# B spread two states ahead instead of three, z inside the state loop, and the prefix reordered, in a Mamba and mixture-of-experts kernel

**Trace summary.** How to read it: one execution, slowest core, us unless ns; L and a number is a source line. 1 busy time by engine, 2 the same in 40 slices (tenths; PEclk the granted TensorE clock), 3 DMA queues, 4 the chain that set the end, 5 groups by cost and what they waited for, 6 DMA issues and landing times.

```text
span 116.4 us, 1124 instructions; the slowest of 8 cores (113.6 to 116.4 us)
## 1 busy us (share of the span) xinstructions
PE 87.7 (75%) x245; PEld 38.7 (33%) x249; DVE 94.5 (81%) x153; ACT 72.2 (62%) x177; POOL 70.5 (61%) x99
## 2 busy tenths in 40 slices
PE   3999999998899599954699355773389994854930
PEld 2435344433543123312233011321047932212520
DVE  0364693858999999999999996997699999999520
ACT  1303409899999978999638179999200999940000
POOL 4070887544429989554979999999600566784000
PEclk9999599999999999999999999589755999999995
DMA  1697000014888000899996003600000000000020
GB/s 37 212 147 257 10 0 0 2 38 51 210 159 306 19 0 3 68 117 80 259 248 198 0 0 73 107 0 0 0 0 0 6 3 0 3 0 0 0 89 15
DMA packets 6071, 7.90 MB, mean 68 GB/s; under 512 B 2092, under 2 KB 3587, under 8 KB 6060
## 3 DMA queue, kind: packets, MB, share of 16 engines
q1 hardware_dynamic: 5752, 7.39, 30.5%
q10 hardware_dynamic: 308, 0.39, 1.1%
HBM read 7.47 MB, written 0.31 MB: 67 GB/s over the span
## 4 chain that ended last, share of the span: by engine, by line
PE 23%; DVE 23%; issue 23%; ACT 15%; POOL 12%; POOLq 0%; DVEq 0%
DVE bu L966 7%; DVE ring L985 7%; PE y L1167 6%; POOL hc L661 5%; PE bu L1083 5%; ACT ring L736 4%; PE bu L1041 4%; DVE w_decay L975 4%; ACT w_decay L720 3%; POOL w_input L584 3%; PE bu L1100 1%; ACT L766 1%; ACT L761 1%; ACT u L765 1%; POOL gates L605 1%
## 5 line engine op out<-in xcount | busy, mean ns | idle before, releaser
L661 POOL TENSOR_TENSOR hc<-ring,C_all 128x512 f32<-128x512 f32 x31 | 39.0, 1272 | 20.7 <-DVE ring L985 20.5
L1167 PE MATMUL y<-hc,early_s 128*128 128x512 f32 x64 | 35.6, 659 | 10.9 <-POOL hc L661 8.2
L985 DVE TENSOR_TENSOR_SCAN ring<-ring,w_decay,bu 128x512 f32<-128x512 f32 x32 | 39.4, 1257 | 0.0
L736 ACT ACTIVATE ring<-dt,early_s 128x512 f32<-128x512 f32 x32 | 20.7, 709 | 0.1
L966 DVE TENSOR_TENSOR bu<-dtu,spread 128x512 f32<-128x512 f32 x32 | 20.3, 679 | 0.0
L1167 PEld LDWEIGHTS y<-hc,early_s 128*128 128x128 f32 x64 | 12.5, 208 | 19.2 <-POOL hc L661 13.8
L729 ACT ACTIVATE w_input<-dt,early_s 128x76 f32<-128x76 f32 (+7 forms) x32 | 12.7, 398 | 8.2 <-DVE w_decay L975 8.2
L1056 PE MATMUL spread<-split_BC,pick 128*128 128x512 bf16 x12 | 4.9, 406 | 10.0 <-DVE bu L966 9.3
L975 DVE TENSOR_TENSOR_SCAN w_decay<-w_decay,w_input 128x228 f32<-128x228 f32 (+3 forms) x8 | 11.1, 1423 | 0.0
L720 ACT ACTIVATE w_decay<-dt,early_s 128x56 f32<-128x56 f32 (+7 forms) x32 | 10.2, 400 | 0.0
L1056 PEld LDWEIGHTS spread<-split_BC,pick 128*128 128x128 bf16 x16 | 1.5, 97 | 23.0 <-DVE bu L966 21.6
(11 more groups left out here) (178 smaller groups left out, 139.2 us busy)
## 6 DMA issues: line engine op xcount, KB each, us to landing
C_all<-BC_rows SPq DMA_DIRECT2D x8, 512.0 KB, 10.9
late_s<-late SPq DMA_DIRECT2D x1, 704.0 KB
B_near<-BC_rows SPq DMA_DIRECT2D x1, 392.0 KB, 9.9
B_deep<-BC_rows SPq DMA_DIRECT2D x1, 300.0 KB, 5.8
x_tok<-x SPq DMA_DIRECT2D x1, 256.0 KB, 5.1
out<-x_tok SPq DMA_DIRECT2D x2, 128.0 KB, 3.0
B_near<-BC_rows SPq DMA_DIRECT2D x1, 224.0 KB, 6.9
early_s<-early ACTq DMA_DIRECT2D x1, 192.0 KB, 4.3
```

Source lines behind the costliest of these rows:

```text
L661: pool.tensor_tensor(hc[:, k % HC_SLOTS, :], ring[:, k % RING, :], C_all[:, n % C_SLOTS, :], ALU.mult).then_inc(S["hc_done"], 1)
L736: act.activation(ring[:, k % RING, :], dt[:, h, OWN], ACT.Exp, scale=A[:, h * NS + s:h * NS + s + 1]).then_inc(S["dA_done"], 1)
L985: dve.tensor_tensor_scan(ring[:, k % RING, :], ring[:, k % RING, :], bu[h][:, :], enters, ALU.mult, ALU.add).then_inc(S["h_done"], 1)
L1167: pe.matmul(y[k % DC][:, :], ident, hc[:, k % HC_SLOTS, :], start=False, stop=False, skip_group_check=True).then_inc(S["hc_used"], 1)
```

**Old kernel.**

| what | before |
|---|---|
| median time | 118.47 us (118.24 to 119.67) |
| profiled execution | 118.38 us, span of its slowest core 116.4 us |
| VectorE busy | 94.5 us (81%) |
| TensorE busy | 87.7 us (75%), weight loads 38.7 us beside them |
| ScalarE busy | 72.2 us (62%) |
| GpSimd busy | 70.5 us (61%) |
| DMA queues | 30.5% and 1.1% of 16 engines' span |
| busy time by 40 slices, VectorE | `0364693858999999999999996997699999999520` |
| busy time by 40 slices, GpSimd | `4070887544429989554979999999600566784000` |

**Reference program.**

```python
xn = layernorm(x)
# Mamba branch, 256 channels, 16 states
u, z = split(xn @ W_in.T)
u = silu(causal_conv4(u) + conv_b)
dt_r, B, C = split(u @ W_x.T)               # 8, 16 and 16 columns
dt = softplus(dt_r @ W_dt.T + b_dt)
h[t] = exp(dt[t] * A) * h[t-1] + (dt[t] * u[t]) * B[t]   # for every channel and state
y = sum_over_states(h * C) + u * D
mamba = (y * silu(z)) @ W_out.T
# expert branch: 8 experts, the best 2 of each token, and a shared one
gate = normalised top 2 of sigmoid(xn @ gate_W) * route_scale
ffn = sum_e gate_e * (gelu(xn @ W1_e + b1) @ W2_e + b2_e) + gelu(xn @ Ws1 + bs1) @ Ws2 + bs2
out = x + mamba + ffn
```

**Modification.** The z products and their silu move from the prefix into the loop. B is spread two states ahead instead of three. The near inputs of the first group of states and the first state's B are spread by f32 products straight from `x_dbl`, without the split and without the trip through DRAM, and VectorE instead of GpSimd multiplies the former. GpSimd takes over the third split part and the norm of the deeper tiles, ScalarE a cast of expert rows. The deeper tiles' transposes, the split and the stages around them are put later, the convolution of the near tokens earlier; there are three warm-up products instead of five. The expert gates' products stand in front of a step's sum rather than behind the sum of the step before.

```diff
--- before.py
+++ after.py
@@ -73,9 +73,9 @@
 RING, HC_SLOTS, C_SLOTS, PAIR = 12, 8, 8, 2
-AHEAD = 3
+AHEAD = 2
 HALVES = 2
-WARM_UP = 5
+WARM_UP = 3
@@ -87,9 +87,9 @@
-NEAR_ITEMS = ["raw_near", "raw", "conv0", "z0", "z1", "x_dbl_near", "dt_near", "x_dbl", "dt0", "dt1"]
-PRE_ITEMS = ["conv1", "dt0", "ffn1", "ffn3", "gate1", "gate3"]
-POST_ITEMS = ["conv0", "x_dbl", "dt1", "ffn0", "ffn2", "shared", "gatesT", "gate0", "gate2"]
+NEAR_ITEMS = ["raw_near", "raw", "conv0", "x_dbl_near", "x_dbl", "dt_near", "dt0", "dt1", "B_near"]
+PRE_ITEMS = ["conv1", "z1", "dt0", "ffn1", "ffn3", "gate1", "gate3"]
+POST_ITEMS = ["conv0", "z0", "x_dbl", "dt1", "ffn0", "ffn2", "shared", "gatesT", "gate0", "gate2"]
@@ -105,9 +105,10 @@
-PE_AT = {'x_dbl': 2, 'dt0': 4, 'dt1': 4, 'ffn0': 7, 'ffn1': 8, 'ffn2': 10, 'ffn3': 10, 'shared': 10, 'gatesT': 14, 'gate0': 15, 'gate1': 15, 'gate2': 18, 'gate3': 19, 'experts': (21, 21, 21, 21), 'flag': 30}
-ACT_AT = {'window1': 5, 'logits': 4, 'silu': 5, 'x_dbl': 10, 'dt': 13, 'window2': 15, 'gelu': 17, 'gates': 18, 'gatesT': 19, 'window3': 20}
-DVE_AT = {'route': 5, 'dt': 13, 'asked': 29, 'gate': (17, 18, 20, 21)}
+PE_AT = {'z0': 1, 'z1': 1, 'x_dbl': 3, 'dt0': 4, 'dt1': 4, 'ffn0': 7, 'ffn1': 8, 'ffn2': 10, 'ffn3': 10, 'shared': 10, 'gatesT': 14, 'experts': (21, 21, 21, 21), 'flag': 30}
+ACT_AT = {'window1': 5, 'logits': 2, 'silu': 7, 'x_dbl': 10, 'dt': 13, 'window2': 15, 'gelu': 17, 'gates': 18, 'gatesT': 19, 'window3': 20}
+PE_FIRST = {'gate0': 16, 'gate1': 16, 'gate2': 19, 'gate3': 20}
+DVE_AT = {'route': 5, 'dt': 13, 'asked': 29, 'gate': (18, 18, 20, 21)}
...
@@ -497,7 +498,6 @@
-            spread_B_near(slice(0, len(GROUPS[0])), "B_near_in0")
@@ -507,7 +507,7 @@
             spread_C(0)
-            spread_B_near(slice(len(GROUPS[0]), NS - DEEP_STATES), "B_near_in1")
+            spread_B_near(slice(len(GROUPS[0]), NS - DEEP_STATES), "B_near_in")
@@ -528,10 +528,17 @@
             pool.memset(gates_c[:, :, :], 0.0).then_inc(S["zeroed"], 1)
+            pool.memset(one_col[:, :], 1.0).then_inc(S["zeroed"], 1)
...
             pool.memset(split_BC[:, :], 0.0).then_inc(S["split_zeroed"], 1)
-            pool.memset(one_col[:, :], 1.0).then_inc(S["zeroed"], 1)
+            for buf in (w_decay, w_input):
+                for g in GROUPS[:NEAR_GROUPS]:
+                    w = 1 + WIN[g[0]]
+                    pool.memset(buf[:, :, AT[g[0]]:AT[g[0]] + len(g) * w].rearrange("p h (s w) -> p h s w", w=w)[:, :, :, 0:1], 0.0).then_inc(S["consts"], 1)
+                for s in GROUPS[DEEP]:
+                    pool.memset(buf[:, :, AT[s]:AT[s] + 1], 0.0).then_inc(S["consts"], 1)
+            pool.memset(gates[:, :, NE:NE + 1], 1.0).then_inc(S["consts"], 1)
@@ -540,7 +547,6 @@
-            pool.wait_ge(S["consts"], 1)
@@ -555,21 +561,16 @@
-            for buf in (w_decay, w_input):
-                for g in GROUPS[:NEAR_GROUPS]:
-                    w = 1 + WIN[g[0]]
-                    pool.memset(buf[:, :, AT[g[0]]:AT[g[0]] + len(g) * w].rearrange("p h (s w) -> p h s w", w=w)[:, :, :, 0:1], 0.0).then_inc(S["consts"], 1)
-                for s in GROUPS[DEEP]:
-                    pool.memset(buf[:, :, AT[s]:AT[s] + 1], 0.0).then_inc(S["consts"], 1)
-            pool.memset(gates[:, :, NE:NE + 1], 1.0).then_inc(S["consts"], 1)
+            pool.wait_ge(S["rstd_done"], 3)
+            for n in DEEP_TILES:
+                pool.tensor_scalar(normed(n), x_tok[:, n, :], mv[:, n, 0:1], rstd[:, n:n + 1],
+                                   ALU.subtract, ALU.mult).then_inc(S["deep_normed"], 1)
             pool.iota(number[:, :, :], [[0, TT], [1, NE]], base=0, channel_multiplier=0).then_inc(S["consts"], 1)
+            pool.wait_ge(S["A_done"], 1)
+            pool.tensor_scalar(A, A, -1.0, None, ALU.mult).then_inc(S["A_done"], 1)
             pool.wait_ge(S["weights_in"], 16)
-            pool.wait_ge(S["chan_in"], 16)
...
                 pool.tensor_scalar(diag_D[:, h, :], ident, skip[:, h:h + 1], None, ALU.mult).then_inc(S["diag_done"], 1)
-            pool.wait_ge(S["A_done"], 1)
-            pool.tensor_scalar(A, A, -1.0, None, ALU.mult).then_inc(S["A_done"], 1)
@@ -631,9 +632,10 @@
                                    ALU.mult).then_inc(S["upper_conv_w_done"], 1)
-            pool.wait_ge(S["w_dtu_done"], 1)
-            pool.wait_ge(S["B_near_in0"], 16)
-            window_inputs(0)
+            pool.wait_ge(S["BC_mid"], 1)
+            pool.wait_ge(S["upper_conv_w_done"], KCONV)
+            pool.tensor_tensor(split_BC[LOW:P, :], rest_BC[LOW:P, :], split_BC[LOW:P, :], ALU.subtract).then_inc(S["BC_split"], 1)
+            pool.wait_ge(S["BC_split"], 1)
@@ -642,7 +644,7 @@
                     if k == POOL_AT["window%d" % g]:
-                        pool.wait_ge(S["B_near_in1"], 16)
+                        pool.wait_ge(S["B_near_in"], 16)
@@ -670,14 +672,14 @@
             act.preload_act_table_set("silu_and_others")
+            act.wait_ge(S["xT_done"], 1)
+            act.activation(xnT[:, 4 * P:6 * P], y[0][:, 0:2 * P], ACT.Copy).then_inc(S["xnT_done"], 1)
...
             act.activation(conv_w_all[:, KCONV * P:], pre_bank[:, :], ACT.Copy).then_inc(S["conv_w_copied"], 1)
@@ -686,15 +688,12 @@
             act.activation(u[:, 1, NEAR], convolved[:, NW:DC * NW], ACT.Silu, bias=conv_b[:, 1:2])
-            act.wait_ge(S["near_filled"], near("conv0"))
-            act.activation(u[:, 0, OWN], bu[0][:, :], ACT.Silu, bias=conv_b[:, 0:1]).then_inc(S["u_done"], 1)
...
             act.activation(u[:, 1, OWN], convolved[:, DC * NW:], ACT.Silu, bias=conv_b[:, 1:2]).then_inc(S["u_done"], 1)
-            for h in range(DC):
-                act.wait_ge(S["near_filled"], near("z%d" % h))
-                act.activation(zs[:, h, :], (post_bank, pre_bank)[h][:, :], ACT.Silu).then_inc(S["zs_done"], 1)
+            act.wait_ge(S["near_filled"], near("conv0"))
+            act.activation(u[:, 0, OWN], bu[0][:, :], ACT.Silu, bias=conv_b[:, 0:1]).then_inc(S["u_done"], 1)
@@ -705,14 +704,14 @@
-            softplus_log(soft_near[:, :, :], 1)
...
             act.wait_ge(S["split_zeroed"], 1)
-            act.activation(split_BC[MID:P, :], bu[0][MID:P, :], ACT.Copy).then_inc(S["BC_high"], 1)
-            act.wait_ge(S["x_dbl_done"], 2)
-            act.activation(split_BC[0:2 * NS, :], x_dbl[0:2 * NS, OWN], ACT.Copy).then_inc(S["BC_high"], 1)
+            act.activation(split_BC[MID:P, :], spread[0][MID:P, :], ACT.Copy).then_inc(S["BC_high"], 1)
+            softplus_log(soft_near[:, :, :], 1)
+            for h in range(DC):
+                softplus_log(soft[:, h, :], 2 + h)
             act.wait_ge(S["xT_done"], 4)
-            act.activation(xnT[:, 0:4 * P], spread[0][:, :], ACT.Copy).then_inc(S["deep_xnT_done"], 1)
+            act.activation(xnT[:, 0:4 * P], post_bank[:, :], ACT.Copy).then_inc(S["deep_xnT_done"], 1)
@@ -763,9 +762,15 @@
                     act.activation(u[:, h, DEEPER], bank[:, 0:DW], ACT.Silu, bias=conv_b[:, h:h + 1]).then_inc(drained, 1)
+                for h in range(DC):
+                    bank, filled, drained, n = place("z%d" % h)
+                    act.wait_ge(filled, n)
+                    act.activation(zs[:, h, :], bank[:, :], ACT.Silu).then_inc(drained, 1)
...
             def gelus():
+                act.wait_ge(S["late_in"], 16 * N_LATE)
+                act.activation(expert_bf[GP:GK, :], expert_rows, ACT.Copy).then_inc(S["expert_done"], 1)
@@ -788,15 +793,15 @@
             window_decays(0, 0)
-            act.wait_ge(S["BC_rest"], 1)
-            act.activation(split_BC[MID:P, :], rest_BC[MID:P, :], ACT.Copy).then_inc(S["BC_mid"], 1)
-            for h in range(DC):
-                softplus_log(soft[:, h, :], 2 + h)
...
             act.wait_ge(S["dt_done"], 3)
+            act.wait_ge(S["x_dbl_done"], 2)
+            act.activation(split_BC[0:2 * NS, :], x_dbl[0:2 * NS, OWN], ACT.Copy).then_inc(S["BC_high"], 1)
             decay(1)
+            act.wait_ge(S["BC_rest"], 1)
+            act.activation(split_BC[MID:P, :], rest_BC[MID:P, :], ACT.Copy).then_inc(S["BC_mid"], 1)
@@ -887,8 +892,6 @@
             norm(range(4, 6), 1)
-            norm(range(6, TILES), 2)
@@ -910,19 +913,17 @@
+            conv_weights()
+            norm(range(6, TILES), 2)
...
             dve.tensor_copy(xnT[:, 6 * P:8 * P], y[1][:, 0:2 * P]).then_inc(S["xnT_done_dve"], 1)
-            conv_weights()
             convolve(0, 1, RAW_NEAR, NW, NW)
-            convolve(1, 1, DC * RAW_NEAR, DC * NW, T)
...
             norm_stats(DEEP_TILES, len(NEAR_TILES))
+            convolve(1, 1, DC * RAW_NEAR, DC * NW, T)
...
             dve.tensor_scalar(x_dbl[:, NEAR], spread[1][0:NX, 0:NW], core[0:NX, VALID + 2:VALID + 3], one_row, ALU.mult, ALU.add).then_inc(S["x_dbl_done"], 1)
-            dve.wait_ge(S["late_in"], 16 * N_LATE)
-            dve.tensor_copy(expert_bf[GP:GK, :], expert_rows).then_inc(S["expert_done"], 1)
-            norm(DEEP_TILES, 3)
@@ -934,25 +935,29 @@
             own_v = (pre_bank, y[1])
```

(131 more changed lines are left out.)

**Forecast.** VectorE's scans were taken to set the loop's pace, after a prefix whose savings come off the end. 118.5 - 5.2 (prefix) + 0.8 + 0.4 (given back) - 0.4 (gates) = 114.1 us, between 111.8 and 116.6.

**After the run.** New time over old: 1.0132, so slower.

The kernel with the change took 120.07 us (median; 119.76 to 120.47). The kernel before, run once more beside it, took 118.43 us (118.24 to 119.67). The ratio is 1.0132, 95% interval 1.0069 to 1.0196: slower by 1.3%, where 114.1 us was forecast.

A forecast was written before the change was run, and what follows sets the result against it.

The forecast's parts named there:

- 5.2 us out of the prefix: Prefix before VectorE's loop: the first input term should start near 25.5 us instead of 30.69 us, 5.2 us earlier.
- 0.8 and 0.4 us given back in the loop: Loop: about 0.8 us for two near inputs on VectorE, about 0.4 us for TensorE's wait and late fourth-state spread.
- 0.4 us gained there: Around the gates: only 0.4 us gained from spreading B two ahead and the later first gate; window inputs stay on GpSimd.
- What the prefix loses comes off the end.: Prefix to end of kernel: VectorE sets the loop's pace, so the prefix's 5.2 us should shorten the whole time.
- The chain behind the eviction of the own dt, B and C (`x_dbl`): From that eviction to the first input term: 8.1 us before, about 1.3 us less without split and deeper copy.
- The eviction itself: Prefix: the own x_dbl, evicted at 22.58 us before, should be evicted near 18.7 us.
- VectorE's norms, 1.11 us: Prefix: 1.11 us of norms on VectorE counted as removed from the path to the first input term.
- The stop of TensorE at the loop's step 1 for the silu ahead of z: Loop's step 1: TensorE waits for the silu and spreads the fourth state's B late, costing about 0.4 us.
- The strongest way to the other side: TensorE's step 1 stop delays fourth spread and sums about 4 us, silu a decay: 118.5 us or slightly above; within 2%: 0.10.

**Why the prediction was wrong.**

The change was forecast to take 114.1 us, by a sum of 5.2 us out of the prefix, 0.8 and 0.4 us given back in the loop, and 0.4 us gained there. The kernel went from 118.43 to 120.07 us (ratio 1.0132). The main cause is that the loop took back 4.4 us on the slowest core, more than the 2.7 us that the prefix gave. Half of it lies at the head of the loop (2.2 us): the second and the fourth state wait for their spread B, the latter because TensorE waits for ScalarE's silu ahead of the z products, and VectorE has taken over the near inputs. The other half lies ahead of the expert gates: 1.05 us because one reload of C was issued late, and 1.17 us because TensorE ran at half clock there. The reload is the piece that one edit mended: with only this DMA issued ahead of the wait for the deeper B rows, the changed kernel took 118.08 us.

- **"What the prefix loses comes off the end."** This step failed. The first input term came earlier on every core (mean 26.6 instead of 29.8 us), and on the slowest core nothing of it reached the end. VectorE never idled in the early loop before the change, so it looked like the only thing to move. But ScalarE, TensorE and SyncE (which issues the DMAs) each work in an order of their own, and their waits for one another did not move with VectorE. The rule for next time is to follow each of these queues to its next wait for another engine.
- **The size of the prefix's gain.** 5.2 us were forecast, the slowest core got 2.7 us and the mean of the cores is 3.2 us. The chain behind the eviction of the own dt, B and C (`x_dbl`) was sized right: 6.85 us from 21.15 to 28.00, against 6.8 forecast. The eviction itself was forecast at 18.7 us; it came between 18.1 and 19.6 us on the five cores whose TensorE was at full clock from about 5 us on, and at 21.15 to 21.4 us on the other three, the slowest among them. There the product that spreads the convolution's weights took 2.07 us after three warm-up products, against 1.13 us before. Five warm-up products mended that product on every core and left the kernel at 120.41 us, so a longer warm-up isn't the cure. One term of the forecast was not on the path: VectorE's norms, 1.11 us, stood ahead of an eviction that then still waited 0.45 us for TensorE.
- **From the first input term to the seventh state, 2.2 us given back where about 1.2 had been counted for all of the loop.** The two near inputs on VectorE cost 0.6 to 0.7 us, against 0.8 forecast. The wait of the second state for its spread, 0.65 us, was not in the sum. The stop of TensorE at the loop's step 1 for the silu ahead of z was in the sum, at 0.4 us; it made the fourth state wait 1.07 us. Routing work moved the other way by 0.3 us. Spreading B three ahead freed the fourth state's input term, and its second scan then waited 0.95 us for a decay. Spreading the second state's B earlier removed that state's wait of 1.0 us, and the fourth state's wait grew from 1.1 to 2.1 us. With z's work left out the fourth state's wait was gone and it started 1.1 us earlier, counted from the first.
- **From the seventh state to the fourth gate, 2.2 us lost where 0.4 us gained were forecast.** The prediction saw that GpSimd's window inputs set the gates and took GpSimd's chain to begin as early as VectorE allows. It did not follow the chain back to its start. The later silu stretch, with z in it, makes the deeper rows of `x_dbl` leave 2.7 us later (46.96 instead of 44.22 us); SyncE issues the reload of C behind them, at 50.64 instead of 47.91 us; it lands at 59.35 us, and GpSimd's product of the seventh state starts at 59.47 us, over a microsecond past its scan. From there GpSimd has no idle time up to the sum that releases the gate, which starts 1.05 us later, counted from the input term of the seventh state. With the reload issued first that sum was back in time on every core (24.54 us on the slowest, 24.57 us before the change), and the whole part took 26.6 to 27.2 us on the cores instead of 27.7 to 29.1 us.
- **TensorE's clock at the gates was not in the sum.** The sum ahead of the fourth gate took 1.12 to 1.13 us on all eight cores before the change. It took 2.07 us on the slowest core after it, and with the reload issued first still 1.4 to 2.1 us. In one run two cores with the same order of work differed by 1.2 us from the seventh state to the fourth gate, with a granted clock of 0.96 and 0.50, and the faster one took the 26.0 us of before. Why the changed kernel is at half clock there is not shown.
- **The strongest way to the other side** was named, and by its mechanism (TensorE stopped until ScalarE reaches its silu) it did happen, with 1.1 us instead of the 4 us told. The time fell within 2% of before, to which a chance of only 0.10 was given, too low for a change that puts new waits between three engines that each work in order.
- **Spreading two ahead instead of three** is not a cause: the kernel before with only that changed took 118.51 us, and the kernel after with it undone 120.21 us. The gates' products stood in the same place between the sums in both kernels, as forecast.
- What stays open, beside the clock: the kernel with the logits drained two steps later took 118.99 us, about 1 us less than the change whole, and its slowest core shows 0.4 us of it at the head of the loop; another 0.7 us lie behind the fourth gate, where the edit does nothing. With the reload first, the way from the first input term to the seventh state is still 28.0 us or more, against 25.7 us before. On its slowest core the waits of the second and the fourth state (1.0 and 1.07 us) and the near inputs (0.6 us), less 0.3 us of routing, make up 2.4 of the 2.6 us.

**What to carry to other kernels.**

Where a prefix is shortened, read for every engine that works in order (the one that issues the DMAs too) what it waits for next, and whether that wait moves along. A reload whose own data is long ready loses time behind a wait for something else: here it had landed only 0.7 us ahead of the end of the scan on the slowest core before the change, and one line of order was worth 1.05 us of the way to the gate and 2.0 us of the measured time. Work moved out of a busy prefix into "slack" of the loop, as z here, is free only if it doesn't stand between two engines that wait for each other: look at which later item on each queue comes behind it. When one wait is removed and the time stays, look for the same number of microseconds at the next wait. And when an edit gives back more than the wait that it removed, look for what else differed, as the clock did here.

**What the runs showed of the hardware.**

- **TensorE's clock differs between cores that run the same program.** In the changed kernel the same f32 product of 1 x 512 by 1 x 128 took 2.07 us on three cores and 1.12 to 1.37 us on the other five, starting between 4.6 and 5.1 us, behind the same three warm-up products. Around the gates the sum of one step took 1.12 us at a granted clock of 0.96 and 2.08 us at 0.50, which are the levels of 2.4 and 1.2 GHz. The Trainium skill, "TensorE: Matmul & The Clock Gate", section "What's actually happening", says that the default is the throttled state and that activity releases it. These traces agree as far as the first products of every core ran slow and later ones fast. On the slowest core the record of the granted clock has 1.00 for the first 24 us although this product, at 5 us, took twice its time, so early in a span durations are the safer evidence.
- **GpSimd and VectorE slow each other, and the one that starts second pays.** In the changed kernel GpSimd's product began 0.02 us behind a VectorE add of two SBUF tensors: the product took 2.25 us instead of 1.27 us, the add 1.15 us. With B spread three ahead, on one core the product began first, and the add took 2.20 us:

```profile
57.39 1.26 POOL L663 TENSOR_TENSOR hc<-ring,C_all 128x512 f32<-128x512 f32 x1 [1.53 <-DVE ring L993]
57.49 2.20 DVE L1021 TENSOR_TENSOR dt<-relu,soft 128x976 f32<-128x976 f32 x1
```

  The Trainium skill, "GPSIMD Engine Reference", section "Key points", says that GpSimd shares its SBUF interfaces with VectorE and that VectorE instructions with two SBUF inputs contend with it. These traces agree: 0.98 us were lost beside an add of 1.15 us.
